# Early expert pairs, late expert pairs and boundary waits of a routed expert layer on one Trainium2 core

## The chip, the cores and the metric

One core of one Trainium2 chip runs the whole program. The metric is device time in microseconds (us) of one execution; a kernel's time is the median of several. All times of the trace are counted from the start of the profiled span.

## The reference, cut to what matters

8192 tokens of 256 values are normalised. A branch s is a gated recurrence over the sequence. The other branch is a routed layer with 32 experts, of which each token takes four, and a shared expert; the output is x + s * silu(y + z).

```python
dest = jnp.where(keep, fe * cap + pos, E * cap)          # cap = 1280 rows per expert
buf_tok = jnp.full((E * cap + 1,), N, jnp.int32).at[dest].set(tok)[:-1]
xe = xp[buf_tok].reshape(E, cap, DIM)
h = silu(einsum('ecd,edh->ech', xe, w1)) * einsum('ecd,edh->ech', xe, w3)
out = einsum('ech,ehd->ecd', h, w2) * buf_w.reshape(E, cap, 1)
y = zeros((N + 1, DIM)).at[buf_tok].add(out.reshape(E * cap, DIM))[:N]
z = (silu(xf @ sw1) * (xf @ sw3)) @ sw2
```

With the reference's inputs the experts 0 to 3 get 1011, 1207, 1039 and 1194 rows, and 14 of the 32 get more than 1024.

## The kernel before, in words

**Units.** A pair is 256 rows (two tiles of 128). Every matmul product is made from high and low parts in three matmuls (L781 to L783 for the two products up, L799 to L801 for the product down). An expert has four pairs, and a fifth where it has more than 1024 rows; `has_fifth` and packed flags tell which.

**Phase A** (32 pairs in order of tokens): normalisation, recurrence, shared expert and routing. GpSimd (POOL) writes each token's row with its weights into the DRAM tensor `slot_rows`, 16 indirect DMAs for a group of 512 tokens (L679). SyncE (SP) stored blank rows into the places of the first experts beforehand (L423). z goes to the DRAM tensor `y_sum` (L433, L528).

**Expert phase.** For each pair TensorE (PE) multiplies up, transposes the rows of the next pair between the two products (`look_ahead`, L910, transposes at L765, which wait for `row_loaded` of that pair's buffer), and multiplies the pair before down. ScalarE (ACT) takes the high part of the transposed rows (L1075), silu (L1081) and the high part of the activation (L1087), and copies the next expert's matrices from `raw` into `w_hl` (L1039). VectorE (DVE) takes the low parts (L1317, L1327, and L1310 for the matrices), the product of the two halves (L1323) and scales the result of the pair before into one of five result buffers (L1580, L1581). POOL adds it to `y_sum` with two indirect DMAs a pair (`add_pair`, L646, DMA at L650). Before the first pair of an expert is added, all adds of the expert before have to have landed (`all_added`, L684), since the same token may stand in both.

**Order of the work.** Pairs are queued by hand on every engine. Before the loop over experts, the first three pairs of the experts 0 and 1 run, while the last tokens are still being scattered; `load_early` (L474) waits for the scatters that such a pair needs, of which `landed` tells the number. Then the loop runs over the experts 2 to 31 and at the end come the last pairs of the experts 0 and 1.

SP issues every load in program order, and a wait of one holds up all behind it. Rows come into five buffers in `rows[0]` to `rows[2]` (`ask_rows`, L470), matrices into three places of `raw` (`load_raw`, L439: each load waits until ACT and DVE have taken the matrix that stood there). Blank rows behind an expert's last row are stored by `store_zeros` (L449, DMA at L457). The steps just ahead of the loop are these:

```python
            load_raw(3, 1)
            load_raw(3, 2)
            sp.wait_ge(counts_ready, 2)
            sp.wait_ge(zero_ready, 2)
            store_zeros(3)
            sp.wait_ge(scattered[2], ALL_SCATTERED)
            sp.wait_ge(scattered[3], ALL_SCATTERED)
            sp.wait_ge(counts_ready, 3)
            ask_rows(2, 3, 2)
```

**Tail.** `y_sum` comes back in 32 chunks of 256 KB (`load_y`, L577) into buffers that have become free, ACT takes silu into PSUM (L1200), DVE multiplies with s (L1642) and adds x (L1645; twelve of these adds are POOL's, L723), SP stores 32 chunks (`store_out`, L581). POOL counts `sums_done` up to 1 when every add except those of the late pairs has landed, and to 2 at the very end (L709, L720); the first 20 chunks need the first only, as no late pair has a token there.

## Time and profile before

| what | value |
|---|---|
| median of 3 runs | 1208.68 us (1204.29 to 1228.93) |
| profiled execution, its own time | 1197.79 us |
| span in it, first to last instruction | 1195.9 us |
| mean granted TensorE clock | 0.913 |
| busy PE, DVE, POOL, ACT | 84%, 66%, 61%, 49% |

A timeline or window is read against the span: phase A ends near 450 us, the expert phase near 1148 us. A line such as `[3.33 <-DVE y_more L1581]` is idle time of the engine ahead of the instruction and what ended it. "remote" stands where a semaphore's update ended the wait and the profile has no instruction for it. Matmul ends are modelled.

### The profile page before, as it was taken

What the parts mean: (1) busy time and instruction counts of PE and PEld (TensorE: products, weight loads), DVE (VectorE), ACT (ScalarE), POOL (GpSimd) and SP (SyncE); (2) the same over time, 40 slices, a digit from 0 to 9 for tenths busy, and PEclk for the clock granted to TensorE, in tenths of its full rate; (3) what the DMA queues carried; (4) which work ended last, traced back from release to release, by engine and by line L of the source; (5) the groups of instructions that cost most, each with busy time, mean ns of one, the idle gap of its engine ahead of it and who ended that gap; (6) DMA issues with size and microseconds to landing.
All of it is one profiled execution on the core that took longest, in us unless ns stands there. A gap on an engine that the chain in (4) does not pass through costs nothing.

```text
span 1195.9 us, 29588 instructions
## 1 busy us (share of the span) xinstructions
PE 1007.3 (84%) x7998; PEld 980.2 (82%) x7998; DVE 792.4 (66%) x2551; ACT 587.6 (49%) x1114; POOL 734.1 (61%) x571
## 2 busy tenths in 40 slices
PE   6776877787768765899999999999999999999920
PEld 4675777676657755899999999999999999999920
DVE  6657656566556643676776776776776777777777
ACT  5657656565666632344444444444444444444442
POOL 1156665566666663666766766656677666676745
PEclk8789778888898987899999999999999999999975
DMA  9933332233333335787877878878978898888799
GB/s 277 284 108 108 119 110 102 98 109 114 113 121 114 111 122 158 145 187 154 177 156 159 157 146 175 155 156 161 195 147 162 167 179 163 187 156 182 121 240 361
DMA packets 169412, 190.20 MB, mean 159 GB/s; under 512 B 19545, under 2 KB 161154, under 8 KB 169346
## 3 DMA queue, kind: packets, MB, share of 16 engines
q1 hardware_dynamic: 115408, 117.91, 33.5%
q0 software_dynamic: 53312, 71.50, 33.0%
q8 instruction: 30, 0.49, 0.2%
q14 instruction: 36, 0.29, 0.1%
q10 hardware_dynamic: 626, 0.01, 0.0%
HBM read 87.21 MB, written 105.79 MB: 161 GB/s over the span
## 4 chain that ended last, share of the span: by engine, by line
PE 56%; DVE 4%; another core or an unknown queue 1%; issue 0%; ACT 0%; DVEq 0%; ACTq 0%
PE h L781 11%; PE h L783 11%; PE h L782 11%; PE yb L801 6%; PE yb L799 6%; PE yb L800 6%; PE xt L765 5%; DVE s_all L1645 2%; DVE s_all L1642 2%; DVE y_more L1581 0%; ACT acth L1087 0%; DVE xl L1317 0%; DVE y_idx L1580 0%; ACT xh L1075 0%
## 5 line engine op out<-in xcount | busy, mean ns | idle before, releaser
L650 POOL DMA_INDIRECT y_sum<-y_more,y_idx x220 | 353.7, 1608 | 199.1 <-issue 124.7
L781 PE MATMUL h<-xh,w_hl 128*128 (+1 forms) x1392 | 421.5, 303 | 13.3 <-DVE xl L1317 12.0
L783 PE MATMUL h<-xl,w_hl 128*128 (+1 forms) x1392 | 405.4, 291 | 0.0
L782 PE MATMUL h<-xh,w_hl 128*128 (+1 forms) x1392 | 404.2, 290 | 0.0
L679 POOL DMA_INDIRECT slot_rows<-rows,dest_idx x256 | 257.4, 1005 | 186.4 <-issue 71.6
L781 PEld LDWEIGHTS h<-xh,w_hl 128*128 128x128 f32 x1392 | 276.3, 198 | 15.6 <-issue 14.4
L782 PEld LDWEIGHTS h<-xh,w_hl 128*128 128x128 f32 x1392 | 276.8, 199 | 0.0
L783 PEld LDWEIGHTS h<-xl,w_hl 128*128 128x128 f32 x1392 | 276.3, 199 | 0.0
L1087 ACT ACTIVATE acth<-act 128x512 fp32r<-128x512 f32 x174 | 109.8, 631 | 325.9 <-PE yb L801 283.9
L1327 DVE TENSOR_TENSOR actl<-act,acth 128x512 fp32r<-128x512 f32 x174 | 120.6, 693 | 187.2 <-ACT acth L1087 165.3
L799 PE MATMUL yb<-w_hl,acth 128*128 128x256 f32 x696 | 198.1, 285 | 7.6 <-DVE y_more L1581 6.0
L801 PE MATMUL yb<-w_hl,actl 128*128 128x256 f32 x696 | 198.0, 284 | 0.2 <-issue 0.2
L800 PE MATMUL yb<-w_hl,acth 128*128 128x256 f32 x696 | 197.7, 284 | 0.0
L1081 ACT ACTIVATE act<-h 128x512 f32<-128x512 f32 x174 | 104.2, 599 | 128.2 <-remote 48.1
L765 PE MATMUL xt<-ident,rows 128*128 128x128 f32 x700 | 111.9, 285 | 61.3 <-ACT rows L1014 59.5
L1317 DVE TENSOR_TENSOR xl<-xt,xh 128x512 f32 (+1 forms) x175 | 120.0, 686 | 33.5 <-ACT xh L1075 26.0
L799 PEld LDWEIGHTS yb<-w_hl,acth 128*128 128x128 f32 x696 | 133.7, 192 | 8.6 <-issue 8.6
L765 PEld LDWEIGHTS xt<-ident,rows 128*128 128x128 f32 x700 | 84.1, 146 | 65.4 <-ACT rows L1014 63.1
L801 PEld LDWEIGHTS yb<-w_hl,actl 128*128 128x128 f32 x696 | 133.3, 192 | 0.0
L800 PEld LDWEIGHTS yb<-w_hl,acth 128*128 128x128 f32 x696 | 133.3, 191 | 0.0
L1323 DVE TENSOR_TENSOR act<-act,h 128x512 f32<-128x512 f32 x174 | 118.0, 678 | 18.2 <-remote 16.5
L650 POOL DMA_INDIRECT y_sum<-yw,y_idx x64 | 101.8, 1591 | 38.6 <-DVE yw L1581 21.2
(215 smaller groups left out, 1420.3 us busy)
## 6 DMA issues: line engine op xcount, KB each, us to landing
rows<-slot_rows SPq DMA_DIRECT2D x143, 289.0 KB
raw<-L_ffn_w SPq DMA_DIRECT2D x99, 256.0 KB
slot_rows<-rows SPq DMA_DIRECT2D x47, 289.0 KB, 10.6
x_all<-L_attn_x SPq DMA_DIRECT2D x16, 512.0 KB
out<-s_all SPq DMA_DIRECT2D x32, 256.0 KB, 6.2
y_sum<-yw SPq DMA_DIRECT2D x31, 256.0 KB
slot_rows<-rows,dest_idx POOLq DMA_INDIRECT x256
y_sum<-y_more,y_idx POOLq DMA_INDIRECT x220
```

The costliest lines, as they stand in the source:

```text
L650: pool.indirect_dma_start(y_dram, bass.IndirectOffsetOnAxis(y_idx[:, buf, t:t + 1], 0), y_out[buf][:, t, :], None, bounds_check=token_boun ...
L679: pool.indirect_dma_start(slot_rows, bass.IndirectOffsetOnAxis(dest_idx[slot][:, t, k:k + 1], 0), rows[slot][:, t, :], None, bounds_check= ...
L765: last = nc.tensor.transpose(xt[:, k * PAIR + t * P:k * PAIR + t * P + P], rows_t[:, t, k * P:k * P + P], ident[:, :])
L781: mm(out, high, xh[:, k, cols], start=(k == 0), stop=False)
L782: mm(out, low, xh[:, k, cols], start=False, stop=False)
L783: ins = mm(out, high, xl[:, k, cols], start=False, stop=(k == KD - 1))
L799: mm(dst, acth[:, c:c + P], wts[:, 4, k, :], start=(k == 0), stop=False)
L800: mm(dst, acth[:, c:c + P], wts[:, 5, k, :], start=False, stop=False)
L801: ins = mm(dst, actl[:, c:c + P], wts[:, 4, k, :], start=False, stop=(k == KD - 1))
L1317: v.tensor_tensor(xl[:, :, cols], xt[:, :].rearrange("p (k t) -> p k t", k=KD), xh[:, :, cols].bitcast(F32), ALU.subtract).then_inc(xl_rea ...
L1323: v.tensor_tensor(act[:, :], act[:, :], h3[:, :], ALU.mult).then_inc(act_ready, 1)
L1327: v.tensor_tensor(actl[:, :], act[:, :], acth[:, :].bitcast(F32), ALU.subtract).then_inc(actl_ready, 2)
```

## The change

- Nine early pairs: the first three pairs of the experts 0, 1 and 2 (`LATE = 3`). The results of the first eight go to buffers in the first 16 tiles of `x_all` (the ninth's to `yw`), their rows into four buffers behind them in `x_all`.
- The input's tiles that are overwritten are loaded once more, 13 loads of 256 KB, one behind the SP section of each of the experts 8 to 20; the tail waits for them.
- The first three pairs of expert 3 are asked for before the loop (`load_first`). The loop runs over the experts 3 to 31; `load_raw(4, ...)` and `store_zeros(4)` come ahead of it, and the load of expert 3's fourth pair now waits until both stores of zeros have landed.
- The last pairs of three experts stand at the end. Two matrices of expert 2 are loaded into `rows[3]` beforehand, the third into `raw[2]` when expert 1's has been taken.
- POOL's stop: behind the last pair of an expert POOL waits for that pair to land only where its tokens can meet those of the next expert's first pair (`count_apart`, 5 more DVE steps, and one small matmul `first_half` in phase A); else it waits one pair later.
- `zeros_again` moves from the second to the sixth early pair. The number of blank stores at the start (18) is the same. The order of the buffers that take chunks in the tail is `raw` (3), `rows[3]` (2), then the others.

```diff
-EARLY = 3
+EARLY = 4
+LATE = 3
+EARLY_PAIRS = 3 * LATE
+EARLY_BUFS = 4
+X_FROM = 8
-PREFILLS = EARLY * STRIDE // PAIR
+PREFILLS = LATE * (PAIRS + 1) + 3
@@ SP, ahead of the loop and in it
+            def load_first(j, buf, slot):
+                wait_landed(LATE, j)
+                sp.wait_ge(scattered[slot], ALL_SCATTERED)
+                ask_rows(LATE, j, buf)
...
+            load_early(8)
             load_raw(3, 1)
+            load_first(0, 3, 0)
             load_raw(3, 2)
+            load_first(1, 0, 0)
+            load_raw(4, 0)
+            load_first(2, 1, 1)
+            load_raw(4, 1)
+            load_raw(4, 2)
             sp.wait_ge(counts_ready, 2)
             sp.wait_ge(zero_ready, 2)
-            store_zeros(3)
+            store_zeros(LATE)
+            store_zeros(LATE + 1)
             sp.wait_ge(scattered[2], ALL_SCATTERED)
             sp.wait_ge(scattered[3], ALL_SCATTERED)
             sp.wait_ge(counts_ready, 3)
-            ask_rows(2, 3, 2)
+            stored_first = sp.snap(zeros)
+            sp.wait_ge(zeros_stored, stored_first)
+            ask_rows(LATE, 3, 2)
...
+            with sp.Fori(X_FROM, X_FROM + X_AGAIN) as e:
+                section(e)
+                load_x_again(e - X_FROM)
@@ SP, at the end
+            for n in range(2):
+                sp.dma_start(spare_raw(n), weight_view((w1, w3)[n][LATE - 1, :, :])).then_inc(spare_loaded, 16)
...
+            load_raw(E + 2, 2, 2)
+            load_rows(2, PAIRS, 0, sooner=2)
@@ POOL
+            def added_ahead(e):
+                for n in range(1, PAIRS):
+                    if not is_zero(adds_done(e, n)):
+                        pool.wait_ge(added[n], adds_done(e, n))
+                pool.wait_ge(added[PAIRS], fifth_adds(count.fifths_now()))
             def section(e, w_slot):
+                apart = pool.value_load(free_after[0:1, bass.ds(e, 1)], min_val=32, max_val=32 * E)
                 def body(slot):
                     add_pair(slot, slot == PAIRS)
                     if slot == 0:
-                        all_added(e)
+                        pool.wait_ge(added[0], apart)
+                        added_ahead(e)
+                    elif slot == 1:
+                        pool.wait_ge(added[0], adds_done(e, 0))
...
+            for late in range(LATE):
+                with pool.If(fifth_of[late] > 0):
+                    add_pair(PAIRS, True)
+                add_pair(late + 1)
+                pool.wait_ge(added[late + 1], adds_done(E + 1, late + 1))
+                hold(added[PAIRS], fifth_adds(count.fifths_now()))
             pool.sem_inc(sums_done, 1)
@@ DVE
+            for q in range(EARLY_PAIRS):
+                e, n = divmod(q, 3)
+                pair(*next_early(q), ((q - 1) // 3, EARLY_HOME + q - 1, 0) if q else None, splits=(n,), w_next=(e + 1) % 2,
+                     split=e * 3 + 7, after_down=n == 0)
+                if q == 3:
+                    count_fifths()
+                elif q == 5:
+                    zeros_again()
```

## Rows read from the trace of the kernel before

**Rows 1.** First line of the page.

```profile
span 1195.9 us, 29588 instructions
```

**Rows 2.** Windows: busy time and count of PE, PEld, DVE, ACT, POOL; PEclk; DMA share; GB/s.

```profile
450.00:480.00 30.00, 17.60 (x125) 17.19 (x126) 10.64 (x32) 6.54 (x12) 11.92 (x12) 0.77 0.47 146
...
510.00:540.00 30.00, 30.00 (x257) 30.00 (x256) 20.41 (x54) 13.18 (x24) 18.17 (x12) 1.00 0.89 188
...
1110.00:1140.00 30.00, 29.96 (x255) 29.75 (x254) 22.75 (x60) 13.94 (x26) 22.84 (x15) 1.00 0.69 114
```

**Rows 3.** Timeline of ACT and PE, 446 to 520: start, us, instruction, idle before.

```profile
464.85 0.60 ACT L1081 ACTIVATE act<-h 128x512 f32<-128x512 f32 x1 [11.54 <-remote]
```

**Rows 4.** The same of PE, its two long idle times.

```profile
467.30 0.58 PE L781 MATMUL h<-xh,w_hl 128*128 x1 [11.96 <-DVE xl L1317]
...
491.12 0.55 PE L799 MATMUL yb<-w_hl,acth 128*128 128x256 f32 x1 [3.33 <-DVE y_more L1581]
```

**Rows 5.** Chain that ended last, in order of time: start, us, what.

```profile
496.41 0.21 PE h L783
496.62 0.14 PE h L781
```

**Rows 6.** Timeline of SP, 502 to 520.

```profile
503.43 0.37 SPq L443 DMA_DIRECT2D raw<-L_ffn_w  x1
505.36 0.40 SPq L457 DMA_DIRECT2D slot_rows<-rows  x1
506.29 3.24 SPq L471 DMA_DIRECT2D rows<-slot_rows  x3
...
518.76 0.37 SPq L443 DMA_DIRECT2D raw<-L_ffn_w  x1
```

**Rows 7.** Timelines of PE, DVE and ACT, 507 to 520.

```profile
512.13 0.60 PE L765 MATMUL xt<-ident,rows 128*128 128x128 f32 x4
516.84 0.60 PE L765 MATMUL xt<-ident,rows 128*128 128x128 f32 x4
...
517.95 0.68 DVE L1310 TENSOR_TENSOR w_hl<-raw,w_hl 128x512 fp32r<-128x512 f32 x1
...
516.24 0.62 ACT L1039 ACTIVATE w_hl<-raw 128x512 fp32r<-128x512 f32 x1
```

**Rows 8.** From issue to landing, the tail's loads (L578), then its stores (L586).

```profile
DMA to landing us min/median/max: 2.8/5.2/6.6
...
DMA to landing us min/median/max: 3.5/6.2/8.0
```

**Rows 9.** Timelines of SP and PE, 440 to 520: first row load and its transposes.

```profile
443.23 3.61 SPq L471 DMA_DIRECT2D rows<-slot_rows  x2
...
447.70 1.05 PE L765 MATMUL xt<-ident,rows 128*128 128x128 f32 x4
```

**Rows 10.** Windows of 5 us, in the loop and in the tail.

```profile
515.00:520.00 5.00, 5.00 (x44) 5.00 (x44) 3.72 (x10) 2.25 (x4) 2.13 (x2) 1.00 0.81 201
...
1155.00:1160.00 5.00, 0.00 (x0) 0.00 (x0) 4.87 (x8) 3.74 (x7) 4.08 (x4) 0.50 1.12 335
```

**Rows 11.** Timeline of DVE, four linked steps on the fifth-pair flags.

```profile
491.79 0.80 DVE L1498 SCALAR_TENSOR_TENSOR logits<-logits 1x31 f32<-1x31 f32 x4
```

**Rows 12.** Timelines of SP, DVE and POOL in the tail.

```profile
1143.44 0.88 SPq L578 DMA_DIRECT2D rows<-y_sum  x2
...
1166.76 1.41 SPq L578 DMA_DIRECT2D w_hl<-y_sum  x3
...
1148.96 0.68 DVE L1642 TENSOR_TENSOR s_all<-gb,s_all 128x512 f32<-128x512 f32 x1
...
1187.70 1.26 DVE L1645 TENSOR_TENSOR s_all<-s_all,x_all 128x512 f32<-128x512 f32 x1
...
1144.52 1.54 POOL L650 DMA_INDIRECT y_sum<-y_more,y_idx  x1 [3.26 <-DVE y_more L1581]
...
1153.67 1.54 POOL L650 DMA_INDIRECT y_sum<-y_more,y_idx  x1 [5.76 <-issue]
```

More of the change, by code:

```diff
@@ L360, in __init__ @@
                 self.flags, self.flag = eng.alloc_register(name + "_flags"), eng.alloc_register(name + "_flag")
[L361 removed]
+                self.behind = [eng.alloc_register(f"{name}_behind{e}") for e in range(LATE)]
             def load_flags(self):
@@ L644, in _, with add_rows @@
             count = PairCounter(pool, "pool")
-            def add_pair(buf, fifth=False):
-                p = count.now()
+            def add_rows(buf, p, landed_on):
                 for t in range(2):
@@ L650, in add_pair, with add_early @@
                     pool.indirect_dma_start(
-                        y_dram, bass.IndirectOffsetOnAxis(y_idx[:, buf, t:t + 1], 0), y_out[buf][:, t, :], None,
-                        bounds_check=token_bound, oob_is_err=False, compute_op=ALU.add).then_inc(added[buf], 16)
+                        y_dram, bass.IndirectOffsetOnAxis(y_index(buf, t), 0), y_out[buf][:, t, :], None,
+                        bounds_check=token_bound, oob_is_err=False, compute_op=ALU.add).then_inc(landed_on, 16)
+            def add_pair(buf, fifth=False):
+                add_rows(buf, count.now(), added[buf])
                 count.next(PAIRS if fifth else 0)
+            def add_early(q):
+                add_rows(EARLY_HOME + q, q, early_added if q else added[PAIRS])
+                count.next(0)
             for g in range(GROUPS):
@@ L810, in positions @@
                     pe.wait_ge(pos_taken, g)
+                if g == GROUPS // 2:
+                    mm(first_half, ones[:, 0:1], seen[:, :], start=True, stop=True)
                 for t in range(GT):
@@ L978, in _ @@
                 step(1, 3, next_fills(E, 3), 1, PAIRS)
-            down_before(count.now(), w_hl[1])
+            up_splits_ready(E + 2)
+            step(0, 0, next_fills(E, 0) + 1, 1)
+            splits_ready(E + 2)
+            with pe.If(count.flag_behind(2) > 0):
+                step(0, None, 0, 0, PAIRS)
+            down_before(count.now(), w_hl[0])
         @block.scalar
@@ L1034, in _, with split_high @@
             done(av(wo[96:97, :], ls[0][0:1, 0:D], ACT.Copy))
-            def split_high(wts, loads, matrices=range(3)):
+            def split_high(wts, loads, matrices=range(3), view=raw_view):
                 for n in matrices:
-                    sc.wait_ge(raw_loaded[n], loads)
-                    av(wts[:, 2 * n, :, :], raw_view(n), ACT.Copy).then_inc(wh_ready, 1)
+                    if view is raw_view:
+                        sc.wait_ge(raw_loaded[n], loads)
+                    else:
+                        sc.wait_ge(spare_loaded, 32)
+                    av(wts[:, 2 * n, :, :], view(n), ACT.Copy).then_inc(wh_ready, 1)
             assert n_setup[0] == SETUP_ACT
@@ L1155, in _, with pair @@
             count = PairCounter(sc, "act")
-            def pair(splits=(), w_next=None, loads=None, after_down=False, slot=0, at_once=()):
+            def pair(splits=(), w_next=None, loads=None, after_down=False, slot=0, at_once=(), view=raw_view,
+                     last=False):
                 q = count.now()
@@ L1178, in section @@
                 slots(sc, count, body)
-            for n in range(3):
-                pair((n,), 1, 32, n == 0)
-            for n in range(3):
-                pair((n,), 0, 48, n == 0)
+            for e in range(LATE):
+                for n in range(3):
+                    pair((n,), (e + 1) % 2, e * 16 + 32, n == 0)
             sc.wait_ge(counts_ready, 3)
@@ L1189, in _ @@
                 pair(slot=PAIRS)
-            pair()
+            pair((2,), 0, (E + 3) * 16, True, at_once=(0, 1), view=spare_raw)
             with sc.If(count.flag_behind(1) > 0):
                 pair(slot=PAIRS)
+            pair()
+            with sc.If(count.flag_behind(2) > 0):
+                pair(slot=PAIRS, last=True)
             pairs = count.now()
@@ L1469, in mark_late @@
             def mark_late():
-                first, second = (needed[:, (e * AHEAD + 1) * GROUPS + 1:(e * AHEAD + 2) * GROUPS] for e in range(2))
-                count_link(v.tensor_tensor(first, first, second, ALU.mult))
-                v.tensor_scalar(last_sums[:, 0:GROUPS - 1], first, -1.0, 2.0, ALU.mult, ALU.add).then_inc(late_known, 1)
+                ends = [needed[:, (e * AHEAD + 1) * GROUPS + 1:(e * AHEAD + 2) * GROUPS] for e in range(LATE)]
+                for other in ends[1:]:
+                    count_link(v.tensor_tensor(ends[0], ends[0], other, ALU.mult))
+                v.tensor_scalar(last_sums[:, 0:GROUPS - 1], ends[0], -1.0, 2.0, ALU.mult, ALU.add).then_inc(late_known, 1)
             def zeros_again():
```

259 lines of the change are left out of this document (154 added, 105 removed).

## The prediction, made before the changed kernel ran

> **What bounds the kernel now.** I read the windows by stage first. In the loop over the experts PE is busy without a gap, 30.00 of 30 us with 257 matmuls at the full granted clock early in it and 29.96 with 255 at its end [rows 2]. So an edit that only makes POOL, SP or DVE wait less inside the loop gives nothing there; it counts only if it makes PE wait. Between phase A and the loop it is otherwise: from 450 to 480 PE is busy for 17.60 of 30 us at a mean clock of 0.77 [rows 2]. The timelines say where. ACT's silu of the first early pair ends an idle time of 11.54 us with "remote" as its releaser [rows 3], and PE idles 11.96 us behind it and later 3.33 us [rows 4]. The chain shows what comes after an idle time: PE steps at 0.21 us a matmul until 496.41 and at 0.12 us soon after 496.62 [rows 5], which are the two levels of the clock, 1.2 and 2.4 GHz. Last comes the tail: SP begins to load sums at 1143.44, DVE works from 1148.96 to 1188.96 (1187.70 + 1.26) with hardly a gap, and the span ends 6.9 us later, at 1195.9 [rows 1, 12].
>
> **The change, part by part.** I count by PE's time up to its last matmul, then by the tail.
>
> *The wait for the zeros, ahead of the loop.* SP works in order, so this part is found by lining up its rows. In the kernel before, `load_raw(3, 2)` goes out at 503.43, as soon as the sixth early pair has split its matrix; a store of zeros follows at 505.36 (1.56 us after the issue ended at 503.80), and the fourth pair of expert 2 is asked for at 506.29 [rows 6]. It is needed in the look-ahead at 512.13 [rows 7], 5.8 us later. In the changed kernel the same place is three pairs later, with more in it. The third split of the ninth pair ends at 518.63 (517.95 + 0.68) [rows 7]; the load that waits for it goes out at 518.76 and takes 0.37 [rows 6]. Then come two stores of zeros, not one: 519.13 + 1.56 = 520.69, issue 0.40, + 1.56 = 522.65. Then SP waits for the landing of the second, and only then asks for the fourth pair of expert 3. Look-aheads come 4.71 us apart (512.13 to 516.84 [rows 7]), so this pair, three after the one at 512.13, is needed at 526.25.
>
> How long a store of 289 KB and a load of 289 KB take to land here is not shown by a row. From the tail I have both bounds for 256 KB: loads 2.8 us at best and 5.2 in the median, stores 3.5 and 6.2 [rows 8], the medians under a DMA share of 1.12 where the loop has 0.81 [rows 10]. The first row load of the phase was asked for at 443.23 and transposed at 447.70, so it took at most 4.47 us [rows 9]. I take 4.0 for each, nearer to the best than to the median. Rows then land at 522.65 + 4.0 + 4.0, with 0.05 to issue: 530.70. PE stands still for 4.5 us. By the best landings it is 2.75 us (529.00), by the medians 7.85 us (534.10). Nothing else can cover it: DVE's `take_meta` of the same pair waits for the same rows ahead of its product for the pair in work, so DVE and ACT stop too. Behind the waiting instruction on SP stand the fifth pair of expert 3 and the first of expert 4; they were issued within 3.24 us in the kernel before [rows 6], so they land about 534, and the next look-ahead comes no sooner than 4.7 us after 530.7. The stall happens once.
>
> By the Trainium skill (DMA: Bandwidth & Descriptors, "Two DMAs through the same engine are not ordered") two transfers in one queue aren't ordered, and a transfer that reads what another wrote has to wait for its completion semaphore; so the new wait cannot be had cheaper by the queue's order. The same page ("Anatomy of one DMA") prices a DMA that GpSimd issues at 2.0 us and its bytes at 436 GB/s, 2.7 us for 289 KB, which is below the best landing in the tail; by an estimate from it the stall would be 1.9 us and the sum 2.6 us lower.
>
> *The clock after it.* After 3.33 us of idle PE worked at the low level from 491.12 to 496.62 [rows 4, 5], 5.5 us, of which 1 - 0.12/0.21, or 2.4 us, are lost. I add 2.4 us (nothing, at the least, if so short a gap were forgiven).
>
> *DVE's five more steps* stand in the fourth early pair behind `count_fifths`, ahead of the low part that PE waits for. Four such linked steps took 0.80 us [rows 11], so 1.0 us. If DVE has slack there it is nothing; I take 1.0.
>
> *The late pairs.* The third matrix of expert 2 can be loaded only when expert 1's has been split, one pair earlier. By the loop's pattern that load goes out 0.13 us after the split, at 518.76 [rows 6], lands 4.0 us later at 522.76, and ACT's copy of the next pair is due 4.71 us after the one at 516.24, at 520.95 [rows 7]: 1.8 us late. ACT's other work lies behind that copy, and PE has part of a pair in hand, so I take 1.0 us, between nothing and 4.2 (all of it and the clock). The two further matrices come into free space long before.
>
> *POOL's later stop* takes waits off an engine on which PE doesn't wait [rows 2]: nothing in the loop. *Results and row buffers in the input's place* likewise: in the early stretch no idle time of DVE ends in a landed add, PE's two long ones end in DVE's low part and DVE's result [rows 4]. The input's 13 loads of 256 KB lie in the loop beside a DMA share of 0.81 to 0.89 [rows 2, 10]: nothing, if rows still come ahead. The product that marks late chunks and the small matmul cost some 0.2 us each and fall against the transposes that the very last pair no longer makes: nothing. Blank stores at the start: the same count.
>
> Up to PE's last matmul: 4.5 + 2.4 + 1.0 + 1.0 = +8.9 us.
>
> *The tail.* With five late pairs instead of three (expert 0 has none beyond its fourth, 1 and 2 have a fifth), `sums_done` 1 comes two pairs, 9.4 us, earlier against PE's end. Eleven chunks find free buffers then; 2.88 MB at 335 GB/s [rows 10] is 8.6 us of transfers moved under PE's work. But DVE can start no sooner, for it takes the last result first, and its 40.0 us stay. What can be won lies behind it: 6.9 us now, against about 4.0 for an issue and the best store [rows 8, 12], so 2.9 at most. `sums_done` 2 may work against it. POOL's steps in the tail took 9.15 us for one pair and its landing (1144.52 to 1153.67) and 13.1 for two (to 1166.76) [rows 12]; now one, two and two make 35.3 us from a start 9.4 earlier: 1170.3, which is 3.6 us later than before, or earlier by up to as much if landings are quick. DVE would wait for some 2.5 us of that. I take -2.0, between -2.9 and +2.5.
>
> **Sum:** +8.9 - 2.0 = +6.9 us. The profiled execution took 1197.79 us (span 1195.9 [rows 1]), so one like it would take 1204.7. The median of the runs is 1208.68, 10.9 above that execution; I carry the difference over: 1215.6 us. That is 0.6% more, and a measurement of this kernel can tell about 2% (24 us) from no change.
>
> **The rivals.** (1) *The new wait is covered*: PE reaches that look-ahead late for another reason, or landings are quick. Then 4.5 and 2.4 fall away: 1208.7. For it: the early pairs were slower than the loop's. Against it: both ends of the comparison move with PE's pace. (2) *Faster: the two long idle times before the loop go*. Their cause is not in the rows; "remote" may have to do with SP's or POOL's work, which is arranged otherwise now. Without them and the low clock after each, 11.96 + 2.4 + 3.33 + 2.4 = 20.1 us fall away: 1195.5. Against it: the scatters of the last group, SP's requests and ACT's program up to there stay as they are. (3) *The first landings are as slow as the slowest of the tail*, 8.0 and 6.6 us [rows 8]: rows at 537.3, a stall of 11.05 us, 1222.2. Against it: the DMA share of 0.81. (4) *Slower: the input's loads collide with row loads*. Each is 0.8 us at 335 GB/s, and if rows came so late that each delayed PE with its clock, 13 x (0.8 + 2.4) = 41.6 us: 1257. It decides at the point where a row load in the loop has less than 0.8 us to spare; buffers are asked for again about four pairs, 18.8 us, before they are needed, so I hold it unlikely.
>
> **How the numbers follow.** Forecast 0.60; (1) 0.15, (2) 0.10, (3) 0.11, (4) 0.04. The range reaches below (1) and close to (2), since the median of a few runs of this kernel moves by itself (its runs lie between 1204 and 1229), and over (3): 1197 to 1229. Faster by over 2% would need all of (2) and more: 0.03. Slower by over 2%: (4), and a part of (3) with a disturbed median, 0.07. Within 2%: 0.90.
>
> **What would show it.** PE in the second half of the pair three behind the last early one: an idle time of 3 to 8 us ahead of the transposes at L765's place, ended by a row load, with the low clock for some 5 us behind it; on SP a gap between the second store of zeros and the next row load. The loop at 257 matmuls in 30 us as before. POOL's idle time at the boundaries down without any effect on PE. In the tail, loads of sums some 13 us before PE's last matmul, and DVE's 40 us unchanged. I'm wrong if PE doesn't idle there, if the 11.96 us are gone, or if PE has gaps while the input is loaded again.

## The result and the profile after

The changed kernel takes 1218.85 us in the median of 34 runs, the kernel before 1210.6 in the median of 34. The ratio is 1.0052, with a 95% interval from 1.0031 to 1.0073: slower by 6.3 us (3.8 to 8.8), which is clear of zero and far under the 2% that count as a change. The ratio and its interval are taken from fast runs alone (of the changed kernel five slow ones are left out, at 1224 us and more), and so they are not the 8.25 us between the two medians. The profiled execution took 1221.02 us with this span:

```profile
span 1219.2 us, 29759 instructions
```

The two profiled spans differ by 23.3 us, much more than the medians do, so they can't be set against each other as wholes. I cut them at the starts of ACT's silus, one per pair, 174 in each kernel (32 of phase A, then 142 expert pairs), and list also the second trace of the kernel before and the one with two repairs, both from the experiments below. Each entry is a difference of two times in us, starts except for PE's last matmul and the span, which count by their ends:

| stretch | before | before, again | after | after, two repairs |
|---|---|---|---|---|
| start to 32nd silu | 445.22 | 447.18 | 454.01 | 453.15 |
| 32nd to 43rd (early pairs) | 76.65 | 85.67 | 82.43 | 83.29 |
| 43rd to 45th (third pair behind the ninth early one) | 9.42 | 9.42 | 11.81 | 9.42 |
| 45th to 169th (loop) | 583.99 | 584.16 | 584.19 | 584.13 |
| 169th to 171st (late pairs) | 9.41 | 9.41 | 10.27 | 10.27 |
| 171st to 174th | 14.44 | 14.53 | 14.39 | 14.39 |
| 174th to PE's last matmul | 8.63 | 7.85 | 14.14 | 8.06 |
| PE's last matmul to the end of the span | 48.18 | 48.91 | 47.97 | 47.97 |

The first two rows differ by 2 and 9 us between two executions of one kernel and can't show what the change did there. From the 43rd silu on the rows repeat to a few tenths, except PE's last stretch and the tail, which move by some 0.8 us. There the change shows in three places: +2.4, +0.9 and +5.5 to 6.3 us. The loop is as it was, and the tail gave back 0.2 to 0.9 us. From the 43rd silu to the end the changed kernel takes 682.8 us and the kernel before 674.1 and 674.3: 8.5 to 8.7 us more, at the upper end of what the runs show. With the two repairs it is 674.2.

The windows by stage (length; busy time and count of PE, PEld, DVE, ACT, POOL; PEclk; DMA share; GB/s), beside [rows 2, 10]:

```profile
540.00:570.00 30.00, 27.84 (x237) 27.64 (x236) 20.19 (x52) 12.21 (x22) 17.38 (x11) 1.00 0.83 168
...
800.00:830.00 30.00, 30.00 (x256) 30.00 (x256) 21.04 (x54) 13.59 (x25) 20.40 (x14) 1.00 0.81 162
...
1201.00:1211.00 10.00, 0.00 (x0) 0.00 (x0) 9.86 (x13) 1.20 (x2) 5.05 (x4) 0.50 1.00 351
1211.00:1219.00 8.00, 0.00 (x0) 0.00 (x0) 2.11 (x3) 0.00 (x0) 1.26 (x1) 0.50 0.39 131
```

From 540 to 570 PE lacks 2.16 us of its 30, and at a full granted clock of 1.00: it stood still once and lost nothing else. From 800 to 830, while the input is loaded again, it is busy without a gap, as before. The last row is a surprise: in the last 8 us of the span the DMA engines work at a share of 0.39, where the kernel before has 0.87 in its last 8 us.

The timeline shows the places (start, us, engine, line, operation, out<-in, idle time ahead of it and what ended it). Against [rows 4, 6, 7, 12]:

```profile
482.87 0.57 PE L876 MATMUL h<-xh,w_hl 128*128 x1 [10.01 <-DVE xl L1425]
...
531.94 0.37 SPq L483 DMA_DIRECT2D raw<-L_ffn_w  x1
533.87 0.40 SPq L497 DMA_DIRECT2D slot_rows<-rows  x1
...
536.64 0.02 SPq L497 DMA_DIRECT2D slot_rows<-rows  x1
540.25 3.07 SPq L511 DMA_DIRECT2D rows<-slot_rows  x3
...
543.16 0.66 PE L860 MATMUL xt<-ident,rows 128*128 128x128 f32 x4 [2.16 <-DMA rows<-slot_rows]
...
543.77 0.28 PE L877 MATMUL h<-xh,w_hl 128*128 x1
543.89 0.28 PE L878 MATMUL h<-xl,w_hl 128*128 x1
...
1152.94 1.55 POOL L730 DMA_INDIRECT y_sum<-y_more,y_idx  x1 [0.30 <-issue]
1160.93 1.92 POOL L730 DMA_INDIRECT y_sum<-y_more,y_idx  x1 [6.43 <-issue]
...
1167.03 0.15 DVE L1701 CAST y_idx<-meta 128x1 uint32 x1 [5.60 <-DMA y_sum<-y_more,y_idx]
...
1168.35 0.55 PE L894 MATMUL yb<-w_hl,acth 128*128 128x256 f32 x1 [8.46 <-DVE y_more L1702]
...
1211.33 1.26 POOL L818 TENSOR_TENSOR s_all<-s_all,x_all 128x512 f32<-128x512 f32 x1 [1.23 <-DVE s_all L1771]
...
1211.89 1.26 DVE L1774 TENSOR_TENSOR s_all<-s_all,x_all 128x512 f32<-128x512 f32 x1
```

The long idle time before the loop is still there (10.01 us, 11.96 before). SP's load behind the third split goes out at 531.94, the stores of zeros at 533.87 and 536.64, the row load 3.6 us later, and PE's transposes begin when it has landed, 2.16 us late; the matmuls behind them start 0.12 us apart, the upper of the clock's two levels (2.4 GHz). Near the end stands what the forecast didn't have: PE idles 8.46 us before its last twelve matmuls (2.70 at that place in the kernel before), because DVE's result ahead of it waited 5.60 us for an add of POOL's to land. That place in the kernel before:

```profile
1144.96 0.46 PE L799 MATMUL yb<-w_hl,acth 128*128 128x256 f32 x1 [2.70 <-DVE y_more L1581]
```

POOL's rows after the change say why that add was late: it adds one late expert, waits for the landing, adds the next.

The chain of waits (start, us, what) follows both places back to the same transfers:

```profile
536.64 3.59 DMA slot_rows<-rows
540.25 2.87 DMA rows<-slot_rows
...
1152.94 6.87 DMA y_sum<-y_more,y_idx
...
1163.15 3.68 DMA y_sum<-y_more,y_idx
```

### The profile page after: what moved, and what is told of

The parts are those of the page before. It is cut to its first block, busy times and chain, and to the rows that moved or that the text cites. A ratio compares the mean times of both kernels' runs of the same rounds, so it can differ in the third digit from the quotient of the medians.

```text
span 1219.2 us, 29759 instructions
## 1 busy us (share of the span) xinstructions
PE 1010.5 (83%) x7995; PEld 984.8 (81%) x7995; DVE 794.6 (65%) x2558; ACT 588.0 (48%) x1116; POOL 728.5 (60%) x572
## 4 chain that ended last, share of the span: by engine, by line
PE 64%; another core or an unknown queue 10%; DVE 8%; ACT 6%; issue 6%; DMA 3%; SPq 2%; DVEq 0%; ACTq 0%; POOL 0%; POOLq 0%
PE h L876 12%; PE h L878 12%; PE h L877 12%; PE xt L860 6%; PE yb L894 6%; PE yb L896 6%; PE yb L895 6%; DVE s_all L1774 2%; DVE s_all L1771 2%; DMA slot_rows<-rows 1%; ACT rows L1115 1%; ACT L1185 1%; DMA y_sum<-y_more,y_idx 1%; DVE act L1431 1%
## 5 line engine op out<-in xcount | busy, mean ns | idle before, releaser
L730 POOL DMA_INDIRECT y_sum<-y_more,y_idx x208 | 331.5, 1594 | 159.6 <-DVE y_more L1702 102.7
L766 POOL DMA_INDIRECT slot_rows<-rows,dest_idx x256 | 254.6, 994 | 205.6 <-ACT logits L1172 87.3
L860 PE MATMUL xt<-ident,rows 128*128 128x128 f32 x660 | 105.4, 284 | 56.7 <-ACT rows L1115 51.2
L894 PEld LDWEIGHTS yb<-w_hl,acth 128*128 128x128 f32 x696 | 135.4, 195 | 15.8 <-issue 15.8
L895 PEld LDWEIGHTS yb<-w_hl,acth 128*128 128x128 f32 x696 | 135.0, 194 | 0.0
L730 POOL DMA_INDIRECT y_sum<-yw,y_idx x60 | 97.0, 1617 | 54.1 <-DVE yw L1702 33.4
L860 PEld LDWEIGHTS xt<-ident,rows 128*128 128x128 f32 x660 | 79.2, 146 | 61.1 <-ACT rows L1115 54.2
```

The source lines that it names most:

```text
L730: pool.indirect_dma_start(y_dram, bass.IndirectOffsetOnAxis(y_index(buf, t), 0), y_out[buf][:, t, :], None, bounds_check=token_bound, oob_ ...
L766: pool.indirect_dma_start(slot_rows, bass.IndirectOffsetOnAxis(dest_idx[slot][:, t, k:k + 1], 0), rows[slot][:, t, :], None, bounds_check= ...
L860: last = nc.tensor.transpose(xt[:, k * PAIR + t * P:k * PAIR + t * P + P], rows_t[:, t, k * P:k * P + P], ident[:, :])
L894: mm(dst, acth[:, c:c + P], wts[:, 4, k, :], start=(k == 0), stop=False)
L895: mm(dst, acth[:, c:c + P], wts[:, 5, k, :], start=False, stop=False)
```

## Experiments

Eleven are the changed kernel with an edit, one is the kernel before. Time and ratio are against the kernel before, run beside each.

### The zero stores: sooner, and more of them

First edit (SP):

```diff
+            sp.wait_ge(counts_ready, 2)
+            sp.wait_ge(zero_ready, 2)
+            store_zeros(LATE)
+            store_zeros(LATE + 1)
             load_raw(4, 1)
             load_raw(4, 2)
-            sp.wait_ge(counts_ready, 2)
-            sp.wait_ge(zero_ready, 2)
-            store_zeros(LATE)
-            store_zeros(LATE + 1)
```

> The two stores of zeros ahead of the loop, with the waits before them, go out one early pair sooner, ahead of the loads of expert 4's second and third matrix; all else is as after the change. My theory: the idle time of 2.16 us that a row load ends on PE at the third pair behind the last early one (look-aheads 7.03 us apart there, 4.7 elsewhere) is the chain store of zeros, landing, row load. Then it is gone, the look-aheads are 4.7 us apart throughout, and the time falls by 2.3 us (about 1216.5, ratio to the kernel before 1.003). The 8.46 us near the end stay. Rival: the row load itself is slow or the queue is busy there; then at least 1.5 us of idle time stay. Second rival: the time is won there and lost at the next look-aheads, and expert 3's fourth pair still ends where it did.

Measured: 1216.92 us, ratio 1.0046 (1.0020 to 1.0072), too coarse for 2.3 us. The trace decides. SP's timeline of this kernel:

```profile
529.23 2.76 SPq L497 DMA_DIRECT2D slot_rows<-rows  x2
532.27 1.83 SPq L483 DMA_DIRECT2D raw<-L_ffn_w  x2
534.61 3.04 SPq L511 DMA_DIRECT2D rows<-slot_rows  x3
```

The row load goes out 0.5 us behind the end of the third matrix's issue (532.27 + 1.83 = 534.10), where it was 7.9 us (532.31 to 540.25). No idle time stands ahead of PE's transposes from rows between 530 and 560, and the 43rd to 45th silu take 9.45 us. It was the chain, and nothing behind it took its place: the loop's 584.15 us are as before.

The size of this wait isn't fixed. Four variants below leave SP's order here as the change made it; their idle time at this place is 1.18, 1.82, 2.30 and 2.49 us, beside the 2.16 of the changed kernel.

Second edit: two more stores on the same wait.

```diff
             store_zeros(LATE + 1)
+            store_zeros(LATE + 2)
+            store_zeros(LATE + 3)
```

> As after the change, with two more stores of zeros (for the next two experts, which get them again later) ahead of the wait on SP. My theory: the chain third split, stores, landing, row load sets PE's idle time there; each store takes 2.3 to 2.8 us with the two values loaded for it, so the idle time grows from 2.16 to about 6.9 us. And the low clock that the forecast added and that didn't come after 2.16 us comes after this longer one: matmuls at the low level for some 5 us. The time goes up by 4.7 to 7 us, to about 1225 (ratio 1.010). Rival: the stores' landing is not what the row load waits for; then the idle time stays under 3 us. For the clock alone: if it stays high after 6.9 us here, then what PE did around the other idle times counts, and not this one's length.

Measured: 1225.62 us, ratio 1.0097 (1.0064 to 1.0131), within what was expected. Its timeline, SP then PE:

```profile
538.12 7.39 SPq L497 DMA_DIRECT2D slot_rows<-rows  x4
547.64 3.43 SPq L511 DMA_DIRECT2D rows<-slot_rows  x3
...
550.59 1.11 PE L862 MATMUL xt<-ident,rows 128*128 128x128 f32 x4 [5.60 <-DMA rows<-slot_rows]
...
551.72 0.41 PE L879 MATMUL h<-xh,w_hl 128*128 x1
551.93 0.41 PE L880 MATMUL h<-xl,w_hl 128*128 x1
```

Its windows, from the idle time on:

```profile
545.00:550.00 5.00, 0.00 (x0) 0.00 (x0) 1.62 (x6) 0.60 (x1) 1.42 (x1) 0.92 0.41 122
550.00:555.00 5.00, 4.41 (x21) 4.41 (x22) 1.58 (x3) 0.60 (x1) 1.68 (x2) 0.50 0.94 214
```

The idle time is 5.60 us, not the 6.9 expected, since the last store landed in 2.5 us here (547.64 less 545.14, where the chain puts its issue). The low clock came: behind 5.60 us of idle time PE works at a granted clock of 0.50 (1.2 GHz), 0.21 us a matmul, and the two pairs take 17.65 us, that is 8.23 more than 9.42, of which 2.6 are the clock's. Behind the 2.16 us of the changed kernel it had stayed at 1.00, as it did behind 1.18, 2.30 and 2.49 us in three variants. But the length of the idle time doesn't decide it alone. In the kernel in which POOL stops at once (below), whose stores of zeros are those of the changed kernel, PE idled only 1.82 us at this place, and the clock fell:

```profile
533.99 0.94 PE L857 MATMUL xt<-ident,rows 128*128 128x128 f32 x4 [1.82 <-DMA rows<-slot_rows]
...
534.00:539.00 5.00, 5.00 (x30) 5.00 (x31) 1.58 (x3) 0.60 (x1) 3.09 (x2) 0.66 0.92 229
```

There PE made 30 matmuls in 5 us, where the changed kernel makes 45, and the two pairs took 13.04 us: 3.62 more than 9.42, half of it the clock's. What decides it stays open.

### The result buffer near the end

Edit (POOL and DVE): expert 2's fourth pair, late, uses result buffer 0.

```diff
                 with pool.If(fifth_of[late] > 0):
-                    add_pair(PAIRS, True)
+                    if late == LATE - 1:
+                        add_pair(0)
+                    else:
+                        add_pair(PAIRS, True)
...
+            with pool.If(fifth_of[LATE - 1] > 0):
+                pool.wait_ge(added[0], adds_done(E, 0) + 32)
             pool.sem_inc(sums_done, 1)
...
-                pair(None, 0, (2, PAIRS, fifth_adds(count.fifths_now())), slot=PAIRS)
+                pair(None, 0, (2, 0, adds_done(E, 0)), slot=PAIRS)
```

> DVE puts the result of expert 2's fourth pair (late) into the first result buffer, which has been free since the first sums were done, and not into the buffer of all fourth pairs, in which expert 1's may still wait for its add; POOL adds it from there. My theory: PE's 8.46 us of idle time near the end come from DVE's 5.60 us wait for that buffer, because POOL adds the five late pairs one expert after the other, each with its landing. Then the idle time falls to 3 us or less (2.70 at that place in the kernel before), PE ends 5 to 6 us earlier against the pairs before it, and the time falls by as much, to about 1213.3 (ratio 1.001). POOL's second mark of finished sums stays where it is, some 19 us behind PE's end, and DVE's tail doesn't wait for it. Rival: the third matrix of expert 2, which can be asked for only late, holds PE; then 5 us of idle time or more stay. Second rival: the sums are what counts, DVE waits in the tail instead and the time stays within 1 us.

Measured: 1213.48 us, ratio 1.0028 (0.9998 to 1.0057). DVE and PE at that place:

```profile
1158.07 0.15 DVE L1706 CAST y_idx<-meta 128x1 uint32 x1
...
1159.32 0.55 PE L899 MATMUL yb<-w_hl,acth 128*128 128x256 f32 x1 [2.70 <-DVE yw L1707]
```

DVE no longer waits, PE's idle time is the 2.70 us that the kernel before has too, and PE's last matmul comes 8.39 us behind the last silu where it came 14.14. It was the buffer, not a matrix.

Both repairs together:

> The stores of zeros one pair earlier and the other buffer for expert 2's fourth late pair together. My theory: both idle times are gone and their sum of 7.8 us with them: about 1211, the ratio to the kernel before 1.000 (0.998 to 1.003), so that what is left of the change costs or gives less than 2 us. Rival: the tail, which should then begin with eleven loaded chunks, gives its 2 us: 0.998. Second rival: the two overlap in another wait, and the ratio stays above 1.003.

Measured: 1212.82 us, ratio 1.0006 (0.9980 to 1.0033). Both idle times are gone (table above), and the kernel is level with the one before. The tail's 2 us didn't come: 47.97 us. The stores end it: SP sees the last one landed 47.58 us behind PE's last matmul, where it was 47.79 in the kernel before.

### POOL's later stop and DVE's five steps

Edit: the wait for all four pairs stands at the boundary again, and the steps that compute the later stop are gone.

```diff
                     if slot == 0:
-                        pool.wait_ge(added[0], apart)
+                        pool.wait_ge(added[0], adds_done(e, 0))
                         added_ahead(e)
-                    elif slot == 1:
-                        pool.wait_ge(added[0], adds_done(e, 0))
...
-                count_link(v.tensor_copy(flags[:, :], flags_f))
-                count_apart()
+                v.tensor_copy(flags[:, :], flags_f).then_inc(counts_ready, 1)
```

> POOL stops at an expert's boundary as it did before the change (for all four pairs' adds at the first), and DVE's five steps that work out where it may stop later are gone. My theory: the five steps stood before a low part that PE needed, about 1.0 us once, and the later stop itself gives nothing: the loop keeps 257 matmuls in 30 us, POOL's idle time at boundaries goes up, and the time is 1217.8 (ratio 1.004). Rival: the later stop frees result buffers sooner, and without it DVE and then PE wait in the loop: slower by several us, with gaps of PE between 570 and 1140.

Measured: 1218.28 us, ratio 1.0057 (1.0036 to 1.0077). The loop takes 584.08 us with POOL stopping at once and 584.19 with the later stop. What moved is only what POOL waits for. Between 560 and 1120 its idle time ahead of adds that the profile puts down to "issue", so to no result of DVE's, was 43.3 us (30.4 + 12.9) with the later stop and 122.6 (105.8 + 16.8) without, but all its idle time ahead of adds is 176.0 and 181.5 us: with the later stop it mostly waits for DVE instead. PE ahead of the fifth early pair, in this kernel:

```profile
497.16 0.55 PE L891 MATMUL yb<-w_hl,acth 128*128 128x256 f32 x1 [2.50 <-issue]
...
500.39 0.39 PE L873 MATMUL h<-xh,w_hl 128*128 x1 [0.33 <-DVE xl L1422]
```

With the steps this second idle time is 1.29 to 2.54 us in ten traces, and it and the one before it make 3.6 to 5.7 us; without them the two make 2.83 here and 3.02 in the other kernel that lacks the steps (1.68 and 1.34). By this removal the steps cost some 1 us, as forecast. But the kernel before has no such steps either, and its two idle times make 3.65 us (3.33 + 0.32) and, in its second trace, 3.90 (2.83 + 1.07), as much as the changed kernel's 3.67 (2.37 + 1.30). So a cost against the kernel before isn't shown.

### The second loads of the input

Edit: `load_x_again` and the two waits on `x_again` are left out.

```diff
                 section(e)
-                load_x_again(e - X_FROM)
```

> Leaves out the 13 second loads of the input and the waits on them, so the tail adds to the first 26 tiles of results what lies in the input's place then (early results and rows). All else is as after the change. My theory: the loads lie beside work and cost nothing; the loop keeps 257 matmuls in 30 us, and the time is 1218.85 within 1.5 us (ratio 1.004 to 1.006). Rival: they delay row loads or adds; then the time falls by 3 us or more (ratio 1.003 or less), and the loop's pairs from the sixth expert of the loop on get shorter.

Measured: 1219.45 us, ratio 1.0069 (1.0044 to 1.0094): above the expected band, and no gain. The loop takes 584.14 us without the loads and 584.19 with them: there they cost nothing.

### A second trace of the kernel before

> The kernel before once more, for a second trace of it. In five traces of the changed kernel and its variants the stretch from the end of phase A to the tenth early pair is 5.7 to 10.2 us longer than in the one trace of the kernel before, whose execution was 13 us under the median of its runs. My theory: that trace was a quick one of a stretch that varies by itself; this one is some 8 us or more longer there, and the rest (loop, last pairs, tail) is as before within 0.3 us each, with the 2.70 us idle time near the end and no idle time at the first pairs of the loop. Rival: the early pairs themselves became slower by the change; then this trace has the same short stretch, within 2 us.

Measured: 1209.0 us in its one run, and the early stretch takes 85.67 us where the first trace had 76.65; the table above has the rest, which repeats within 0.8 us. So the stretch varies by 9 us with no change at all. It begins with the same two idle times as after the change:

```profile
476.44 0.58 PE L781 MATMUL h<-xh,w_hl 128*128 x1 [10.15 <-DVE xl L1317]
...
500.99 0.36 PE L799 MATMUL yb<-w_hl,acth 128*128 128x256 f32 x1 [2.83 <-DVE y_more L1581]
```

### The late pairs

Edit, on the two repairs: the splits of expert 2's first two matrices move behind the pair's own work (the same on DVE).

```diff
                 act_high(p)
+                if soon:
+                    split_high(w_hl[w_next], loads, soon, view)
                 if after_down:
...
-            pair((2,), 0, (E + 3) * 16, True, at_once=(0, 1), view=spare_raw)
+            pair((2,), 0, (E + 3) * 16, True, soon=(0, 1), view=spare_raw)
```

> Zeros sooner and the other buffer, and ACT and DVE split the first two matrices of expert 2 behind expert 1's fourth pair's own work and no longer ahead of it. My theory: of the late pairs' cost, 0.86 us over two pairs (10.27 where the kernel before has 9.41, with PE idle for 0.55 us before DVE's low part), the cause is that five splits stand in a row on ACT and DVE, three of expert 1 and two of expert 2, and not that expert 2's third matrix lands late, for which ACT waited 0.3 us. Then the two pairs take 9.4 to 9.5 us, the next ones no more than now, and the time falls by 0.8 us, to the level of the kernel before (ratio 0.998 to 1.002). Rival: the third matrix; then the 10.27 stay, or move to the next pair.

Measured: 1213.27 us, ratio 0.9986 (0.9957 to 1.0015). The trace contradicts the theory: the two pairs take 9.70 us, but the next three intervals 15.07 where they had 14.39, and the sum is the same. The waits of PE in these pairs, in this kernel (us in total, times, longest):

```profile
PE h L881 <- DVE xl L1432: 0.6, 1, 0.6
```

and those of PE and ACT in the changed kernel:

```profile
PE h L876 <- DVE xl L1425: 0.5, 1, 0.5
...
ACT w_hl L1143 <- DMA raw<-L_ffn_w: 0.3, 1, 0.3
```

PE idles as much as before at the same pair. Neither the splits' place before or behind the pair's own work nor the third matrix (0.3 us late) explains the 0.86 us. What the traces show is that the long interval moves with the splits: in the changed kernel ACT makes three between the 170th and the 171st silu, starts the latter without idling, and the interval is 5.44 us; in this kernel the three stand one pair later, and it is the next interval that takes 5.38 us, the one before it 4.87. In the kernel before at most two stand in a row near the end, and no such interval is above 4.86. No run takes the splits away, so that they are the cause isn't shown.

### The tail

Edit, on the two repairs: ACT issues the last four stores.

```diff
-            for c in range(STORES_SOON, CHUNKS):
+            for c in range(STORES_SOON, CHUNKS - 4):
                 store_out(c)
...
                 av(bank_tiles(c), y_buf(c), ACT.Silu).then_inc(silu_y, 1)
+            for c in range(CHUNKS - 4, CHUNKS):
...
+                sc.dma_start(out_flat[tail_tokens(c), :].rearrange("(t p) c -> p t c", p=P),
+                             s_all[:, tail_tiles(c), :]).then_inc(out_stored, 16)
```

> Both repairs (zeros sooner, other buffer), and ACT issues the last four stores of the output, behind its last silu, in place of SP. My theory of why the tail gave back none of the 2.0 us forecast: SP, not DVE, ends it, since its stores lie behind the loads that wait for the second mark of finished sums, and the last store goes out 2.4 us behind DVE's last add. Then the tail (PE's last matmul to the end) falls from 47.9 to about 45 us, and the time to about 1210 (ratio 0.998). Rival: the stores' own transfers are the limit; then the tail stays within 0.7 us of 47.9.

Measured: 1213.18 us, ratio 0.9995 (0.9967 to 1.0023); the tail is 48.97 us, longer by 1.0. The theory of the issue queue is wrong. The last stores on SP's queue, and ACT's beside them:

```profile
1203.62 6.32 SPq L667 DMA_DIRECT2D out<-s_all  x5
...
1202.67 4.01 ACTq L1319 DMA_DIRECT2D out<-s_all  x4
```

and SP's last stores in the kernel with the two repairs alone:

```profile
1202.61 4.52 SPq L667 DMA_DIRECT2D out<-s_all  x6
```

A store took SP 0.75 us there and 1.26 here: in this kernel the second queue only slowed the first. A window of the tail with the two repairs:

```profile
1197.00:1207.00 10.00, 0.00 (x0) 0.00 (x0) 6.83 (x9) 0.00 (x0) 3.79 (x3) 0.50 1.09 381
```

The DMA engines move 381 GB/s at a share of 1.09, and two queues get no more out of them (383). With POOL's early stop added:

> As the one before, and POOL stops at boundaries as before the change, without DVE's five steps. My theory: DVE's steps are the 1.3 to 2.4 us that PE idles 4 us behind its second long idle time before the loop, ended by DVE's low part (0.33 us without them); so another 1.0 us goes, and the time is about 1209 (ratio 0.997): less than both the kernel before and the changed one, if hardly to be told from the kernel before. Rival: the later stop matters as soon as the last pairs run freely; then POOL's second mark of finished sums comes later and DVE's tail has gaps.

Measured: 1215.21 us, ratio 1.0006 (0.9975 to 1.0036), with a tail of 49.38 us: no gain. Its loop takes 585.27 us, where the two traces of the kernel before and all the others lie between 583.99 and 584.23. DVE and PE in it:

```profile
585.72 0.15 DVE L1709 CAST y_idx<-meta 128x1 uint32 x1 [1.19 <-DMA y_sum<-y_more,y_idx]
...
587.11 0.36 PE L896 MATMUL yb<-w_hl,acth 128*128 128x256 f32 x1 [0.85 <-DVE y_more L1710]
```

Once, DVE had no free result buffer, since POOL was behind with its adds after a stop at an expert's boundary (5.09 us of idle time ahead of its add at 578.76), and PE stood still for 0.85 us. That is the rival named for the experiment on POOL's stop. It shows in one trace of the four whose POOL stops at once, and in none with the later stop.

Next, on the two repairs, POOL leaves out the adds of expert 2's late pairs, so that its second mark comes early:

```diff
-            for late in range(LATE):
+            for late in range(LATE - 1):
...
-            with pool.If(fifth_of[LATE - 1] > 0):
-                pool.wait_ge(added[0], adds_done(E, 0) + 32)
```

> Zeros sooner and the other buffer, and POOL leaves out the adds of expert 2's two late pairs, so that the output lacks them; POOL's second mark of finished sums then comes some 5 us behind PE's last matmul and not 18.5. Theory: the tail ends late because the last twelve loads and most stores can only start at that mark and then fill the DMA engines to the end; with the early mark the tail falls from 47.9 to about 45 us (DVE's 41.3 and one store), the time to about 1210. Rival: the end is set by DVE and the landing of the last store, wherever the mark is; then the tail stays within 0.7 us of 47.9, and the forecast's 2.9 us behind DVE weren't there to be won.

Measured: 1211.67 us, ratio 0.9992 (0.9954 to 1.0030), and a tail of 47.63: the rival by its number, and yet not by its reason. SP saw the last store landed 44.3 us behind PE's last matmul; the span ended 3.4 us after that. The changed kernel does the same, with 3.7 us between them. Its trace has these last records of the engines (start, end, engine, operation), which the profile doesn't count as busy:

```
1211.30 1218.98 POOL DRAIN L67
1215.53 1215.57 SP COMPARE_BRANCH L67
1215.70 1215.71 SP DRAIN L67
1219.03 1219.05 POOL EVENT_SEMAPHORE L67
```

SP is through at 1215.53, 44.3 us behind PE's end; POOL's drain ends at 1218.98, 6.4 us behind POOL's last add (1211.33 + 1.26 = 1212.59), and only then the program ends. So let POOL add its last chunk sooner:

```diff
-POOL_ADDS = range(8, CHUNKS - 1, 2)
+POOL_ADDS = range(8, CHUNKS - 5, 2)
```

> As after the change, but POOL adds the input to ten chunks of the output, the last of them the 27th of 32, and not to twelve up to the 31st; DVE does the other two. Theory: behind the change the tail's end is no longer the landing of the last store (44.3 us behind PE's last matmul, where the kernel before has 47.8) but POOL's last instruction, a drain that ends 6.4 us behind its last add (at 47.7). So the forecast's 2 us of the tail were won in the stores and hidden by the drain. With POOL's last add some 5 us sooner and DVE's end where it is within 0.5 us (two more adds of 0.69 us, fewer slowed ones), the tail falls from 48.0 to 44.5 to 45.0 us and the time by 3 us, to about 1215.7 (ratio 1.002 to 1.003). Rival: the drain waits for the stores or for everything outstanding, whatever POOL's last add; then the tail stays at 47.3 us or more.

Measured: 1219.73 us, ratio 1.0052 (1.0019 to 1.0085): by time no gain can be seen, and the interval holds the expected ratio only at its lower end. The trace shows the tail at 45.04 us, against 47.97 (46.86 to 48.19 in seven other variants, whose stores and POOL adds of the tail are those of the changed kernel):

```profile
1210.40 1.26 POOL L818 TENSOR_TENSOR s_all<-s_all,x_all 128x512 f32<-128x512 f32 x1 [1.23 <-DVE s_all L1771]
...
1213.56 4.36 SPq L667 DMA_DIRECT2D out<-s_all  x4
...
1216.83 0.69 DVE L1774 TENSOR_TENSOR s_all<-s_all,x_all 128x512 f32<-128x512 f32 x1
```

PE ended at 1175.04 in that execution. POOL's last add ends 36.6 us behind it and its drain 43.0, again 6.4 later; DVE ends at 42.5, the last store has landed at 44.7, and the span ends at 45.04. The drain follows POOL's last add and not the stores; out of the way, it leaves the stores as the end. Part of the 2.9 us goes with PE, whose last matmul comes 14.84 us behind the last silu here and 14.14 in the changed kernel: from that silu to the end the gain is 2.2 us, in one trace of each.

No version here is faster than the kernel before by more than its interval: 0.9986 (0.9957 to 1.0015) is the lowest.

## Why the prediction was right and wrong

The forecast of +6.9 us stands against +6.3 (3.8 to 8.8), and 1215.6 us against 1218.85, with medians from 1208.7 to 1213.5 for the kernel before. That the sum fits is luck in part, as misses cancel. From the 43rd silu on the traces have +2.4 for the zeros and the clock where I had 6.9, +0.9 for the late pairs where I had 1.0, +5.5 to 6.3 where I had nothing, and -0.2 to -0.9 in the tail where I had -2.0: 8.5 to 8.7 in all.

*The wait for the zeros, 4.5 us:* right in place, kind and cause (gone with the stores one pair sooner, grown with two more stores), too large in size: 2.16 us, and 1.18 to 2.49 in the five traces with this order, all below my bound from the best landings, 2.75. The third split came sooner than I lined it up: 9.06 us ahead of the need (543.16 - 2.16 = 541.00, less 531.94) and not 7.49 (526.25 less 518.76). The landings I took at 4.0 and 4.0; the chain shows 3.59 and 2.87. Against that, SP needed 4.70 us from the load to the last store's issue, not 3.89. The estimate by bytes and a fixed cost from the Trainium skill (DMA: Bandwidth & Descriptors, "Anatomy of one DMA"), 2.7 us for a transfer, is close for the row load (2.87) and short for the store of zeros (3.59); the stall of 1.9 us by that estimate was nearer than mine. Whether the wait could be had cheaper no run here tests, as every kernel waits for the landing; it can be had earlier.

*The low clock, 2.4 us:* did not come in the changed kernel's trace. It came in one of five traces with this order, behind 1.82 us of idle time and with 1.8 us, and behind 5.60 us, with 2.6. So the term belongs in the sum as a chance, and not as a matter of the stall's length alone; what decides it stays open.

*DVE's five steps, 1.0 us:* about that by taking them away, in rows that scatter by a microsecond; against the kernel before no cost is to be seen.

*The late pairs, 1.0 us:* 0.86 us, but not by the third matrix, for which ACT waited 0.3 us. The time moves with ACT's three splits in a row; that they cause it isn't shown.

*What failed is the step on the late pairs and POOL's chain.* I had worked out that POOL would take 35.3 us for the five late pairs, one expert after the other (33.5 from the first loads of sums at 1150.06 to the second mark, some 12.3 us behind PE's end), and asked only what the second mark would do to the tail. The result buffer of the fourth pairs hangs on the same chain: expert 2's fourth pair comes two pairs, 9.4 us, behind expert 1's, while POOL takes up one expert only when the last has landed. So DVE waited 5.60 us, PE idled 8.46 where it had idled 2.70, and 5.5 to 6.3 us were lost that no term had. My sentence that results and buffers cost nothing looked at the early stretch alone.

*The tail, -2.0 us:* -0.2 to -0.9. Sums were loaded 21.2 us ahead of PE's end, where I had 13, and the last store had landed at 44.3 us and not 47.8. What I took for the end, the last store, was no longer the end; POOL's drain was. But the stores were through that early because PE itself ended late, by the step above, while POOL's chain went on: SP's last twelve loads, which wait for the second mark, begin 13.9 us behind PE's end (14.1 where POOL leaves out expert 2's late adds, with the stores through at 44.3 again). In the five kernels with the other buffer in which POOL adds all late pairs, they begin 17.7 to 20.3 us behind it (19.0 in the kernel before), and the stores are through at 46.1 to 49.0 us, 47.58 with the two repairs alone. So with PE on time the 2 us were not there to be won: the stores follow the second mark, and POOL's drain ends at 46.6 to 47.2 us in these kernels in any case. DVE's 40.0 us became 40.7 (1172.44 to 1213.15).

*Nothing for POOL's later stop and the second loads:* for the loads shown, by taking them away. Without the later stop the loop is the same in one kernel and 1.1 us longer in another, so it costs nothing here, and by that one trace it can save a wait.

*The rivals:* (1), the wait covered, is false as it stands, but half of the stall that I had priced was covered, and quicker landings did part of it. (2), the long idle times go, is false: 10.01 us in the changed kernel, 10.15 in the second trace of the kernel before. (3) is false in its landings. (4), the second loads collide, is false: the loop's pairs don't change.

## What to carry to other kernels

A chain that one engine works through in order (here the adds of the late pairs, each behind the last one's landing) has to be set against every buffer that it frees, and not only against the signal at its end. Where a wait for one's own stores must be added, issue the stores a step sooner rather than argue what their landing costs. And when a tail is shortened, look at what each engine does last, after its last counted instruction.

## What the runs showed that I had not expected

POOL's final drain ends 6.1 to 6.4 us after its last add in the traces of both kernels and of the variants. In the kernel before it ended 46.7 us behind PE's end, 1.1 us before SP was through with the stores, and so it didn't show.

A store of the output lands 2.4 us after its issue when the DMA engines are nearly idle (issue at 1213.17, through at 1215.53) and 3.9 in the kernel before (1191.62 to 1195.55), where they are busier.

DVE's adds of the tail depend on POOL's. Their durations in the changed kernel (ns, shortest/median/longest), and those of one of its multiplications:

```profile
L1774 DVE TENSOR_TENSOR s_all<-s_all,x_all x20: 691/1257/1341, 1173.2 to 1211.9; 128x512 f32<-128x512 f32 x20
L1771 DVE TENSOR_TENSOR s_all<-ls,s_all x8: 674/678/684, 1173.8 to 1205.6; 128x512 f32<-128x512 f32 x8
```

While POOL adds, an add of DVE takes 1.26 us, without it 0.69; the multiplications, with one input in PSUM, take 0.68 throughout. The Trainium skill (SBUF — State Buffer, "Who interferes with whom") says that a DVE instruction with both inputs in SBUF contends with a GpSimd instruction that reads SBUF; the two rows agree. In the last kernel above, DVE did 22 adds instead of 20 and ended 42.5 us behind PE and not 41.9, so POOL's last two adds had saved DVE only 0.6 us while their drain held the end by 2.9.
